# Three raw buffers and three a_lo slots, in a kernel that multiplies a streamed matrix in two parts

## The chip, the cores and the metric

The kernel runs on one core of a Trainium2 chip. The time is device microseconds of one launch; lower is better. Before the change the median of three runs is 1476.21 us (1475.77 to 1476.69). The names of the engines in the profile are PE (TensorE; PEld its weight loads), ACT (ScalarE), DVE (VectorE), POOL (GpSimd) and SP (SyncE, which here only issues loads).

## The reference, cut to what matters

Two graph layers over one dense 8192 x 8192 matrix `adj`; x is 8192 x 128.

```python
neigh = adj @ x
x = layernorm(x + (x @ W_self.T + neigh @ W_neigh.T + b0))
A_t = adj + eye(n)
D_inv = where(A_t.sum(axis=1) > 0, A_t.sum(axis=1) ** -0.5, 0)
x = layernorm(x + relu((D_inv[:, None] * A_t * D_inv[None, :]) @ (x @ W1.T + b1)))
```

## The kernel before

`adj` is cut into 16 x 16 tiles of 512 x 512, stored transposed, 1 MB each in fp32 (TILE = 2048 elements on each of 128 partitions). Every multiplication has the precision of three products: a tile is split into a_hi, its rounding to fp32r by ScalarE (`round_tile`, line 277), and a_lo = raw - a_hi by VectorE (`rest_of_tile`, line 431). The other operand is z (x projected by W_neigh) for the first layer or g (the first layer's result, scaled by D_inv) for the second, each as a hi and a lo part held for all 16 column blocks. TensorE then does eight high matmuls of 128 x 512 (a_hi with both parts of the operand, line 727) and four low ones (a_lo with the hi part, line 733).

The order of the tiles is the list STEPS, 392 steps, made on the host and walked by every engine in the same order. Letters: F is a tile used for the first layer only, D one used for both layers (high and low matmuls twice, banks acc and own), L one used for the second layer with a g that came later, X one of the last stage, in which 16 rows of the second layer are completed. Rows 0 to 15 of the first layer end at steps 15, 31, 47, 63, 83, 102, 120, 137, 160, 183, 205, 226, 254, 283, 313 and 341. The steps of rows 0 to 5, and of 8, 9 and 15 are

```
row 0 FFFFFFFFFFFFFFFF   row 1 FFFFFFFFFFDFFFFF   row 2 FFFFFFFFDFFFDFFF   row 3 FFFFFFDFFFDFFFDF
row 4 FFFFFFFFDLFDLFDLFDLF   row 5 FFFFFFFFDDDLFDLFDLF   (rows 6 and 7 begin with FFFFFFFF too, and end with DLF)
row 8 FFFFFFFFDLDLDLDLDLDLDLD   row 9 LFFFFFFFDDDLDLDLDLDLDLD   (rows 10 to 14: LFFFFFFD, LFFFFFD, LFFFFD, LFFFD, LLFFD and so on)
row 15 LFDDDDLDLDLDLDLDLDLDLDLDLDLD   then L and 49 X
```

In row 0 each step also brings a slice of x (`load_x`, 256 KB), which TensorE projects with four matmuls (`project_x`) and ScalarE and VectorE split into z_hi and z_lo (lines 264 and 390), each right behind its pass over the tile. At a row's end TensorE adds x (line 741) and transposes the sum (line 749), and VectorE measures it. In the last stage each of the 16 result rows needs on ScalarE a relu and a scaling, four pieces each, and on VectorE two additions and the statistics; GpSimd's queue brings spilled sums back and stores results.

What holds a tile back: SyncE issues load t into raw buffer t % RAW when s_lo counts t - RAW + 1, that is when a_lo(t - RAW) has been computed (line 242). ScalarE needs the landing, and a slot of a_hi that TensorE's high matmuls have left (line 273); VectorE needs a_hi(t), and a slot of a_lo that the low matmuls have left (line 427). TensorE needs a_hi(t) for the high and a_lo(t) for the low matmuls. SLOT and HELD give slot and former holder: two slots each until step FOUR = 328, after which the first half of g_hi's and g_lo's room, no longer used, gives two more.

Of the kernel before, what the change touches and what calls it, by code (L numbers as in the profile page):

```python
# [12 lines left out]
P = 128  # L13
F = 128
MB = 512
KC = MB // P
NB = 16
SB = 4
TILE = KC * MB
RAW = 4  # L20
STAGED = 4
LAST = F - 1
EPS = 1e-5
# [51 lines left out]
COUNT = len(STEPS)  # L75
# [8 lines left out]
SCALE = [7] * (NB - 1) + [6]  # L84


LAST_G = max(t for t, (kind, _, j) in enumerate(STEPS) if kind in "DL" and j < 2 * SB)
FOUR = LAST_G + 1 + (LAST_G + 1) % 2
SLOT = [t % 2 if t < FOUR else (t - FOUR) % 4 for t in range(COUNT)]
HELD = [max((u for u in range(t) if SLOT[u] == SLOT[t]), default=None) for t in range(COUNT)]  # L90
DIAGONAL = [t for t, (kind, i, j) in enumerate(STEPS) if kind in "LX" and i == j]


def two_layers(nc, tiles, x_t, w0_t, w1_t, b0, b1, eye, out):
    fp32, fp32r = mybir.dt.float32, mybir.dt.float32r
# [6 lines left out]
    def loads(t):  # L102
        return t // RAW + (t % RAW > 0)

# [16 lines left out]
    with ctx:  # L121
        def sb(name, shape, dt=fp32):
            return ctx.enter_context(nc.sbuf_tensor(name, shape, dt))

        def pb(name):
            return ctx.enter_context(nc.psum_tensor(name, [P, MB], fp32))

        def sem(name):
            return ctx.enter_context(nc.semaphore(name))
# [5 lines left out]
        z_lo = sb("z_lo", [P, NB, KC, F], fp32r)  # L135
        g_hi = sb("g_hi", [P, NB, KC, F], fp32r)
        g_lo = sb("g_lo", [P, NB, KC, F], fp32r)
        a_hi = sb("a_hi", [P, 2, KC, MB], fp32r)
        a_lo = sb("a_lo", [P, 2, KC, MB], fp32r)
        raw = sb("raw", [P, RAW * TILE + MB])  # L140
        acc_t = sb("acc_t", [P, MB])
        wide = sb("wide", [P, MB])
        h = sb("h", [P, MB])
        x1 = sb("x1", [P, MB])
        low_own = sb("low_own", [P, MB])
        low_late = raw[:, RAW * TILE:RAW * TILE + MB]
        wn_t = sb("wn_t", [P, F])
# [26 lines left out]
        sum_t = [acc_t, wide]  # L174
        h2 = [h_v, x1_v, chunked(low_own[:, :]), chunked(low_late)]

        def split(home, more, t):
            if SLOT[t] < 2:
                return home[:, SLOT[t], :, :]
            first = (SLOT[t] - 2) * SB  # L180
            return more[:, first:first + SB, :, :].rearrange("p j c f -> p j (c f)")

        a_hi_at = [split(a_hi, g_hi, t) for t in range(COUNT)]
        a_lo_at = [split(a_lo, g_lo, t) for t in range(COUNT)]

        acc0, acc1, own, ps_tr, late0, late1 = (pb(n) for n in ("acc0", "acc1", "own", "ps_tr", "late0", "late1"))
        acc = [acc0, acc1]
# [15 lines left out]
        s_zp, s_zh, s_z = sem("z_in_psum"), sem("z_hi_ready"), sem("z_ready")  # L203
        s_raw = [sem(f"raw_loaded{n}") for n in range(RAW)]
        s_diag = sem("one_added")
        s_hi, s_lo = sem("a_hi_ready"), sem("a_lo_ready")
        s_hifree, s_lofree = sem("a_hi_multiplied"), sem("a_lo_multiplied")
# [22 lines left out]
        def _(sp):  # L230
            def load_x(j):
                if j >= STAGED:
                    sp.wait_ge(s_zp, j - STAGED + 1)
                sp.dma_start(staged[j % STAGED], x_t[:, j * MB:(j + 1) * MB]).then_inc(s_xs[j % STAGED], 16)
# [3 lines left out]
            for t, (_, row, col) in enumerate(STEPS):  # L238
                if 0 < t < NB:
                    load_x(t)  # L240
                if t >= RAW:
                    sp.wait_ge(s_lo, t - RAW + 1)
                n = t % RAW
# [17 lines left out]
        def _(act):  # L261
# [5 lines left out]
            def round_tile(t):  # L267
                n = t % RAW
                act.wait_ge(s_raw[n], 16 * loads(t))
                if t in DIAGONAL:  # L270
                    act.wait_ge(s_diag, DIAGONAL.index(t) + 1)
                if HELD[t] is not None:
                    act.wait_ge(s_hifree, HELD[t] + 1)
                    act.wait_ge(s_lo, HELD[t] + 1)
                elif SLOT[t] >= 2:
                    act.wait_ge(s_lofree, LAST_G + 1)
                nc.scalar.activation(a_hi_at[t],  # L277
                                     raw[:, n * TILE:(n + 1) * TILE].rearrange("p (c m) -> p c m", c=KC),
                                     ACT.Copy).then_inc(s_hi, 1)
# [70 lines left out]
            for t in range(1, COUNT + 9):  # L350
                if t < COUNT:
                    round_tile(t)
                if t + 1 < NB:
                    round_z(t + 1)
                for row in ended0(t - 2):
                    copy_row(row)
                for row in owned(t - 2):
                    copy_own(row)
                for row in ended0(t - 3):
                    fetch_h(row)  # L360
                for k in ended1(t - 3):
                    if k < NB - 1:
                        relu(k)
                    else:
                        relu_last()
                for row in scaled(t - 1):
                    round_g(row)
                for k in ended1(t - 8):
                    if k < NB - 1:
                        finish(k)  # L370

        @block.vector
        def _(dve):
# [49 lines left out]

            def rest_of_tile(t):
                dve.wait_ge(s_hi, t + 1)
                if HELD[t] is not None:
                    dve.wait_ge(s_lofree, HELD[t] + 1)
                elif SLOT[t] >= 2:
                    dve.wait_ge(s_lofree, LAST_G + 1)
                n = t % RAW  # L430
                nc.vector.tensor_tensor(a_lo_at[t],  # L431
                                        raw[:, n * TILE:(n + 1) * TILE].rearrange("p (c m) -> p c m", c=KC),
                                        a_hi_at[t].bitcast(fp32), ALU.subtract).then_inc(s_lo, 1)
# [111 lines left out]
            for t in range(1, COUNT + 5):  # L545
                if t + 1 in DIAGONAL:
                    add_one(t + 1)
                if t < COUNT:
                    rest_of_tile(t)
# [351 lines left out]
```

## Time and profile before

| | us |
|---|---|
| median of 3 runs | 1476.21 |
| lowest, highest | 1475.77, 1476.69 |
| the profiled execution | 1479.34 |
| its span | 1477.5 |

The profiled execution ran with a mean granted TensorE clock of 0.997 of full. The span is from the first to the last instruction of the core; the trace's times are counted from its start. The page gives busy times and shares of the span. A wait is written "who <- whom: us in total, times, longest". The views of one line give, for DMAs, the time from issue to landing. SPq is the queue of SyncE.

### The profile page before, as it was taken

The numbers are of one execution on the slowest core, as the hardware profiler recorded it, in microseconds if no ns is written. First come the engines' busy times: TensorE is split into PE (matmuls) and PEld (weight loads), VectorE is DVE, ScalarE is ACT, GpSimd is POOL, SyncE is SP. The second block draws the span as 40 slices with busy tenths as digits, with TensorE's granted clock in tenths as the row PEclk, the third lists the DMA queues.
The fourth block names the chain that finished last, engine by engine and source line by source line (L and its number), as shares of the span: only waits on it lengthen the run. The fifth ranks groups of instructions, "written<-read, shape, count | busy, mean of one in ns | idle before, by whom it ended". The sixth has DMA issues, their size and how long they took to land.

```text
span 1477.5 us, 16370 instructions
## 1 busy us (share of the span) xinstructions
PE 1460.9 (99%) x6508; PEld 1197.1 (81%) x6508; DVE 1023.0 (69%) x897; ACT 833.4 (56%) x599; POOL 274.3 (19%) x269
## 2 busy tenths in 40 slices
PE   9999999999999999999999999999999999999996
PEld 7888888888888888788888888888888888888775
DVE  6888778677675866657574666665575556579997
ACT  5766656556463645445453554554554445557985
POOL 0022102022020202002020020010020022134874
PEclk9999999999999999999999999999999999999998
DMA  9999889888787877778686787787787779989995
GB/s 360 359 368 371 338 334 334 318 318 312 294 313 260 329 284 273 301 272 316 228 310 221 266 320 257 268 297 270 256 308 265 261 245 371 389 298 361 340 358 181
DMA packets 71052, 447.77 MB, mean 303 GB/s; under 512 B 8656, under 2 KB 9296, under 8 KB 20928
## 3 DMA queue, kind: packets, MB, share of 16 engines
q1 hardware_dynamic: 59872, 415.59, 76.0%
q0 software_dynamic: 11104, 31.14, 6.9%
q8 instruction: 51, 0.84, 0.2%
q14 instruction: 25, 0.20, 0.0%
HBM read 427.82 MB, written 18.61 MB: 302 GB/s over the span
## 4 chain that ended last, share of the span: by engine, by line
PE 87%; DVE 5%; DMA 4%; issue 2%; ACT 2%; POOL 1%; SPq 0%; DVEq 0%; ACTq 0%; POOLq 0%
PE acc L727 31%; PE acc L733 16%; PE own L727 15%; PE late L727 11%; PE own L733 7%; PE late L733 5%; DMA raw<-tiles 4%; DVE a_lo L431 2%; DVE g_lo L431 1%; ACT a_hi L277 1%; PE acc L741 1%; DVE stats L447 1%; PE ps_tr L749 0%; PE late L720 0%; ACT g_hi L277 0%
## 5 line engine op out<-in xcount | busy, mean ns | idle before, releaser
L431 DVE TENSOR_TENSOR a_lo<-raw,a_hi 128x2048 fp32r<-128x2048 f32 x359 | 821.0, 2289 | 422.6 <-ACT a_hi L277 421.0
L277 ACT ACTIVATE a_hi<-raw 128x2048 fp32r<-128x2048 f32 x359 | 688.2, 1918 | 564.7 <-PE own L727 318.3
L727 PE MATMUL acc<-a_hi,z_lo 128*128 128x512 f32 x1008 | 399.0, 396 | 1.3 <-ACT a_hi L277 1.3
L727 PE MATMUL acc<-a_hi,z_hi 128*128 128x512 f32 x1008 | 392.9, 390 | 0.0
L733 PE MATMUL acc<-a_lo,z_hi 128*128 128x512 f32 x1012 | 272.2, 391 | 0.5 <-DVE a_lo L431 0.5
L733 PEld LDWEIGHTS acc<-a_lo,z_hi 128*128 128x128 f32 x1012 | 189.2, 188 | 42.9 <-DVE a_lo L431 4.0
L727 PEld LDWEIGHTS acc<-a_hi,z_lo 128*128 128x128 f32 x1008 | 189.4, 188 | 42.4 <-issue 2.5
L727 PEld LDWEIGHTS acc<-a_hi,z_hi 128*128 128x128 f32 x1008 | 189.5, 188 | 40.0 <-issue 1.9
L727 PE MATMUL own<-a_hi,g_lo 128*128 128x512 f32 x492 | 191.8, 390 | 0.0
L727 PE MATMUL own<-a_hi,g_hi 128*128 128x512 f32 x492 | 191.5, 389 | 0.0
L727 PE MATMUL late<-a_hi,g_lo 128*128 128x512 f32 x332 | 132.3, 399 | 0.0
L733 PE MATMUL own<-a_lo,g_hi 128*128 128x512 f32 x492 | 132.0, 390 | 0.1
L727 PE MATMUL late<-a_hi,g_hi 128*128 128x512 f32 x332 | 129.4, 390 | 0.0
L733 PEld LDWEIGHTS own<-a_lo,g_hi 128*128 128x128 f32 x492 | 92.2, 188 | 20.3 <-DVE a_lo L431 1.3
L727 PEld LDWEIGHTS own<-a_hi,g_lo 128*128 128x128 f32 x492 | 92.4, 188 | 19.1
L727 PEld LDWEIGHTS own<-a_hi,g_hi 128*128 128x128 f32 x492 | 92.4, 188 | 19.0
L628 POOL DMA_DIRECT2D low_spill<-raw x23 | 20.3, 881 | 436.1 <-DVE raw L485 436.1
L733 PE MATMUL late<-a_lo,g_hi 128*128 128x512 f32 x332 | 88.8, 390 | 0.0
L431 DVE TENSOR_TENSOR g_lo<-raw,g_hi 128x2048 fp32r<-128x2048 f32 x32 | 72.9, 2282 | 5.6 <-ACT g_hi L277 5.6
L277 ACT ACTIVATE g_hi<-raw 128x2048 fp32r<-128x2048 f32 x32 | 61.2, 1916 | 24.9 <-DMA raw<-tiles 15.1
L727 PEld LDWEIGHTS late<-a_hi,g_lo 128*128 128x128 f32 x332 | 62.3, 188 | 14.5 <-issue 1.7
L727 PEld LDWEIGHTS late<-a_hi,g_hi 128*128 128x128 f32 x332 | 62.4, 188 | 14.3 <-issue 1.7
(166 smaller groups left out, 1037.2 us busy)
## 6 DMA issues: line engine op xcount, KB each, us to landing
raw<-tiles SPq DMA_DIRECT2D x391, 1024.0 KB, 6.0
low_spill<-raw POOLq DMA_DIRECT2D x24, 256.0 KB, 6.2
wide<-x_t POOLq DMA_DIRECT2D x16, 256.0 KB, 5.6
x_spill<-x POOLq DMA_DIRECT2D x16, 256.0 KB, 5.0
z_lo<-low_spill POOLq DMA_DIRECT2D x16, 256.0 KB, 8.7
low_spill<-low_own POOLq DMA_DIRECT2D x15, 256.0 KB, 5.9
z_hi<-x_spill POOLq DMA_DIRECT2D x15, 256.0 KB, 7.3
h<-x_t SPq DMA_DIRECT2D x4, 256.0 KB, 9.1
```

The costliest lines, as they stand in the source:

```text
L277: nc.scalar.activation(a_hi_at[t], raw[:, n * TILE:(n + 1) * TILE].rearrange("p (c m) -> p c m", c=KC), ACT.Copy).then_inc(s_hi, 1)
L431: nc.vector.tensor_tensor(a_lo_at[t], raw[:, n * TILE:(n + 1) * TILE].rearrange("p (c m) -> p c m", c=KC), a_hi_at[t].bitcast(fp32), ALU.s ...
L447: done = nc.vector.bn_stats(stats[:, room, c, :], from_h[:, c, :])
L628: pool.dma_start(low_spill[row, :, :], low_late, accum_op=ALU.add).then_inc(s_latest, 16)
L727: done = nc.tensor.matmul(bank[:, :], part[:, c, :], a_hi_at[t][:, c, :], start=first and c == 0 and part is lo, stop=False)
L733: done = nc.tensor.matmul(bank[:, :], hi[:, c, :], a_lo_at[t][:, c, :], start=False, stop=final and c == KC - 1)
L741: nc.tensor.matmul(acc[row % 2][:, :], ws_t[:, :], wide[:, :], start=False, stop=True).then_inc(s_row, 1)
```

## The change

RAW goes from 4 to 3, so a load waits for a_lo of the tile three before it. The semaphores, one for each raw buffer, and the room behind the buffers (low_late) follow. a_hi keeps two slots; a_lo gets three. Slot and holder are now worked out for a_hi and a_lo apart: LAST_G is 327, so a_hi uses two slots until step 328 and then four, a_lo three until step 330 and then five. The instructions of the engines, their order and their number stay as they are; what differs is which waits stand at which count and where a tile's data lie. On a partition the raw room shrinks by 8 KB and that of a_lo grows by 8 KB.

```diff
--- before.py
+++ after.py
@@ -17,7 +17,7 @@
 NB = 16
 SB = 4
 TILE = KC * MB
-RAW = 4
+RAW = 3
 STAGED = 4
 LAST = F - 1
 EPS = 1e-5
@@ -84,10 +84,23 @@
 SCALE = [7] * (NB - 1) + [6]
 
 
+
+HI_SLOTS, LO_SLOTS, MORE = 2, 3, 2
 LAST_G = max(t for t, (kind, _, j) in enumerate(STEPS) if kind in "DL" and j < 2 * SB)
-FOUR = LAST_G + 1 + (LAST_G + 1) % 2
-SLOT = [t % 2 if t < FOUR else (t - FOUR) % 4 for t in range(COUNT)]
-HELD = [max((u for u in range(t) if SLOT[u] == SLOT[t]), default=None) for t in range(COUNT)]
+
+
+def slots(own):
+
+    wide = LAST_G + 1 + -(LAST_G + 1) % own
+    return [t % own if t < wide else (t - wide) % (own + MORE) for t in range(COUNT)]
+
+
+def holders(slot):
+    return [max((u for u in range(t) if slot[u] == slot[t]), default=None) for t in range(COUNT)]
+
+
+HI, LO = slots(HI_SLOTS), slots(LO_SLOTS)
+HI_HELD, LO_HELD = holders(HI), holders(LO)
 DIAGONAL = [t for t, (kind, i, j) in enumerate(STEPS) if kind in "LX" and i == j]
 
 
@@ -135,8 +148,8 @@
         z_lo = sb("z_lo", [P, NB, KC, F], fp32r)
         g_hi = sb("g_hi", [P, NB, KC, F], fp32r)
         g_lo = sb("g_lo", [P, NB, KC, F], fp32r)
-        a_hi = sb("a_hi", [P, 2, KC, MB], fp32r)
-        a_lo = sb("a_lo", [P, 2, KC, MB], fp32r)
+        a_hi = sb("a_hi", [P, HI_SLOTS, KC, MB], fp32r)
+        a_lo = sb("a_lo", [P, LO_SLOTS, KC, MB], fp32r)
         raw = sb("raw", [P, RAW * TILE + MB])
         acc_t = sb("acc_t", [P, MB])
         wide = sb("wide", [P, MB])
@@ -174,14 +187,14 @@
         sum_t = [acc_t, wide]
         h2 = [h_v, x1_v, chunked(low_own[:, :]), chunked(low_late)]
 
-        def split(home, more, t):
-            if SLOT[t] < 2:
-                return home[:, SLOT[t], :, :]
-            first = (SLOT[t] - 2) * SB
+        def split(home, own, more, slot):
+            if slot < own:
+                return home[:, slot, :, :]
+            first = (slot - own) * SB
             return more[:, first:first + SB, :, :].rearrange("p j c f -> p j (c f)")
 
-        a_hi_at = [split(a_hi, g_hi, t) for t in range(COUNT)]
-        a_lo_at = [split(a_lo, g_lo, t) for t in range(COUNT)]
+        a_hi_at = [split(a_hi, HI_SLOTS, g_hi, slot) for slot in HI]
+        a_lo_at = [split(a_lo, LO_SLOTS, g_lo, slot) for slot in LO]
 
         acc0, acc1, own, ps_tr, late0, late1 = (pb(n) for n in ("acc0", "acc1", "own", "ps_tr", "late0", "late1"))
         acc = [acc0, acc1]
@@ -269,10 +282,10 @@
                 act.wait_ge(s_raw[n], 16 * loads(t))
                 if t in DIAGONAL:
                     act.wait_ge(s_diag, DIAGONAL.index(t) + 1)
-                if HELD[t] is not None:
-                    act.wait_ge(s_hifree, HELD[t] + 1)
-                    act.wait_ge(s_lo, HELD[t] + 1)
-                elif SLOT[t] >= 2:
+                if HI_HELD[t] is not None:
+                    act.wait_ge(s_hifree, HI_HELD[t] + 1)
+                    act.wait_ge(s_lo, HI_HELD[t] + 1)
+                elif HI[t] >= HI_SLOTS:
                     act.wait_ge(s_lofree, LAST_G + 1)
                 nc.scalar.activation(a_hi_at[t],
                                      raw[:, n * TILE:(n + 1) * TILE].rearrange("p (c m) -> p c m", c=KC),
@@ -423,9 +436,9 @@
 
             def rest_of_tile(t):
                 dve.wait_ge(s_hi, t + 1)
-                if HELD[t] is not None:
-                    dve.wait_ge(s_lofree, HELD[t] + 1)
-                elif SLOT[t] >= 2:
+                if LO_HELD[t] is not None:
+                    dve.wait_ge(s_lofree, LO_HELD[t] + 1)
+                elif LO[t] >= LO_SLOTS:
                     dve.wait_ge(s_lofree, LAST_G + 1)
                 n = t % RAW
                 nc.vector.tensor_tensor(a_lo_at[t],
```

## Rows read from the trace of the kernel before

**Rows 1.** The page, busy times: engine, busy us (share of span) x instructions.
```profile
PE 1460.9 (99%) x6508; PEld 1197.1 (81%) x6508; DVE 1023.0 (69%) x897; ACT 833.4 (56%) x599; POOL 274.3 (19%) x269
```
**Rows 2.** Waits of PE, 63 to 1300: who waited for whom, us, times, longest.
```profile
PE acc L727 <- ACT a_hi L277: 1.0, 1, 1.0
PE acc L733 <- DVE a_lo L431: 0.4, 2, 0.2
```
**Rows 3.** Waits of all engines and of SyncE's queue, whole span; columns as above.
```profile
DVE a_lo L431 <- ACT a_hi L277: 421.0, 271, 9.5
ACT a_hi L277 <- PE own L727: 318.3, 114, 3.6
...
ACT a_hi L277 <- DMA raw<-tiles: 27.6, 23, 3.4
...
SPq L249 <- DVE a_lo L431: 1216.5, 357, 11.5
```
**Rows 4.** Chain of waits, 108 to 125 and 385 to 398: start us, us, what.
```profile
114.11 1.81 PE acc L727 x8
115.93 0.91 PE acc L733 x4
116.83 0.86 PE acc L741 x2
...
120.46 0.44 PE ps_tr L749 x4
...
389.43 1.81 PE own L727 x8
...
394.87 1.81 PE own L727 x8
```
**Rows 5.** Windows, 1340 to 1454: length, busy per engine, clock, DMA share, GB/s.
```profile
core 0: us, PE busy (x) PEld busy (x) DVE busy (x) ACT busy (x) POOL busy (x), PEclk, DMA share, GB/s
1340.00:1454.00 114.00, 110.84 (x517) 87.10 (x517) 109.43 (x170) 97.59 (x137) 82.60 (x64) 1.00 0.94 346
```
**Rows 6.** Waits of all engines, 1340 to 1460.
```profile
ACT g_hi L277 <- DMA raw<-tiles: 7.5, 7, 2.3
ACT a_hi L277 <- DMA raw<-tiles: 5.7, 5, 2.2
...
PEld acc L733 <- DVE g_lo L431: 5.2, 8, 2.4
PEld acc L733 <- DVE a_lo L431: 4.3, 10, 0.6
```
**Rows 7.** The page, costliest groups: operation xcount | busy, mean ns | idle before.
```profile
L431 DVE TENSOR_TENSOR a_lo<-raw,a_hi 128x2048 fp32r<-128x2048 f32 x359 | 821.0, 2289 | 422.6 <-ACT a_hi L277 421.0
L277 ACT ACTIVATE a_hi<-raw 128x2048 fp32r<-128x2048 f32 x359 | 688.2, 1918 | 564.7 <-PE own L727 318.3
```
**Rows 8.** Timeline of ScalarE, one tile: start us, us, operation, idle before.
```profile
82.87 1.92 ACT L277 ACTIVATE a_hi<-raw 128x2048 fp32r<-128x2048 f32 x1 [0.80 <-PE acc L727]
```
**Rows 9.** Timeline of VectorE, the same tile.
```profile
84.83 2.29 DVE L431 TENSOR_TENSOR a_lo<-raw,a_hi 128x2048 fp32r<-128x2048 f32 x1 [0.41 <-ACT a_hi L277]
```
**Rows 10.** Line 249, 406 to 411: issue ns min/median/max, first to last start; landing.
```profile
L249 SPq DMA_DIRECT2D raw<-tiles x2: 327/328/328, 406.5 to 410.1; - x2
...
DMA to landing us min/median/max: 4.8/4.8/4.8
```
**Rows 11.** Line 249, 63 to 200: landing.
```profile
DMA to landing us min/median/max: 4.7/5.6/9.2
```
**Rows 12.** Line 249, 860 to 1300: landing.
```profile
DMA to landing us min/median/max: 4.7/5.5/9.8
```
**Rows 13.** Timeline of ScalarE and VectorE in row 0, the parts of a z.
```profile
18.88 0.60 ACT L264 ACTIVATE z_hi<-own 128x508 fp32r<-128x508 f32 x1 [1.35 <-PE own L720]
...
19.78 0.68 DVE L390 TENSOR_TENSOR z_lo<-own,z_hi 128x508 fp32r<-128x508 f32 x1
```
**Rows 14.** Line 249, 10 to 63: landing.
```profile
DMA to landing us min/median/max: 6.7/8.0/12.5
```
**Rows 15.** DMA issues: out<-in, queue, count, KB each, median us to landing.
```profile
x<-x_t SPq DMA_DIRECT2D x4, 256.0 KB, 8.8
```
**Rows 16.** Line 249, 1340 to 1454: issues and landing.
```profile
L249 SPq DMA_DIRECT2D raw<-tiles x34: 327/328/328, 1341.8 to 1452.6; - x34
DMA to landing us min/median/max: 5.6/7.2/9.0
```
**Rows 17.** Line 289, the copies of a row's sum: ns min/median/max, first to last start.
```profile
L289 ACT ACTIVATE acc_t<-acc,b_col x16: 667/690/690, 69.6 to 1306.6; 128x512 f32<-128x512 f32 x16
```

## The prediction

> **What bounds the kernel now.** I read the page's busy times first: TensorE is busy 1460.9 of 1477.5 us [rows 1]. Then TensorE's own waits: in the 1237 us from 63 to 1300 it waits 1.4 us for the two roundings together [rows 2]. So a change on another engine is worth nothing until it lets TensorE run dry, and the question is how much room stands behind it. The waits of the whole chip give the order behind TensorE: VectorE's a_lo waits for ScalarE's a_hi (421 us in all), ScalarE's a_hi waits for TensorE's high products, seldom for a load (27.6 us), and SyncE's loads wait for a_lo, 1216.5 us in 357 times [rows 3]. A load is thus held back only by the raw buffer that a_lo gives free, and nearly always arrives before it is wanted.
>
> A tile on TensorE: eight high matmuls 1.81 us and four low ones 0.91 us, 2.72 us for an F, L or X step (114.11, 115.93, 116.83 [rows 4]); a D step has both twice, 5.44 us (389.43 to 394.87 [rows 4]). A row's end adds 0.86 + 0.44 = 1.3 us (116.83 to 117.69, and 120.46 to 120.90). The last stage is another: from 1340 to 1454 VectorE is busy 109.43 of 114 us and TensorE 110.84 [rows 5], ScalarE waits 13.2 us for loads and weight loads wait 9.5 us for the low parts [rows 6]. There nothing has much room.
>
> **The change, part by part.**
>
> *The third a_lo slot.* It lets a_lo(t) start before low(t-2) has ended. But a_lo(t) needs a_hi(t), whose slot is given free by high(t-2), and which takes 1.92 us [rows 7]. The low matmuls after high(t-2) are over 0.91 us later, in a D step 1.81 us later: always before a_hi(t) is ready. No wait of VectorE's on TensorE's low matmuls for a slot shows among the waits (its 271 waits of [rows 3] are for a_hi). In the last stage it is five slots against four, and the same argument holds. Value 0. Could it gain? At most what the weight loads wait for low parts in the last stage, 9.5 us; I take nothing, since those wait for the subtraction's own turn, not its slot.
>
> *The raw buffer removed.* Load t is now issued when a_lo(t-3) is done, not a_lo(t-4). A buffer is held from the issue of its load over landing (L), rounding (1.92) and subtraction (2.29) [rows 7], with about 0.1 between them (rounding 82.87 + 1.92 = 84.79, subtraction at 84.83 [rows 8, 9]). So hold = L + 4.3, and the loads can't come faster than one in hold/3. L is 4.8 us for two loads issued 3.6 us apart [rows 10], and 5.6 in the median from 63 to 200, where loads queue behind each other [rows 11]. With three buffers fewer queue; I take 5.3, between the two. Then:
> - four buffers: (5.6 + 4.3)/4 = 2.48 us a tile, below TensorE's 2.72;
> - three buffers: (4.8 + 4.3)/3 = 3.03 at the least, 3.20 at 5.3, 3.40 at 5.9: above 2.72 by 0.31, 0.48, 0.68. Below the 5.44 of a D step.
>
> So stalls come where at least four short steps (F or L) stand in a row: a_hi(t) may start at the end of high(t-2), and its load was freed by the tile that started at the end of high(t-5), three steps earlier; 3 x 2.72 = 8.16 is less than 9.1 or more, while two short ones and a D (10.88) are enough up to L 6.6. Each run has 1.2 us of room (a_lo(t) is ready 4.3 us after the end of high(t-2), its first low matmul starts 0.91 + 2.72 + 1.81 = 5.44 after it) and mostly one row's end, 1.3 us more. A run of n short steps loses (n - 3) x excess - 2.5. From the step list of rows 1 to 15 the runs are 10, 13, 9, 9, 10, 10, 10, 10, 8, 7, 6, and shorter ones. At 0.48: 0.9, 2.3, 0.4, 0.4, 4 x 0.9, the others nothing: 8 us. At 0.31: 0.6 for the 13, so 1. At 0.68: 2.3, 4.3, 1.6, 1.6, 4 x 2.3, 0.9, 0.2: 20.
>
> *Late loads among D steps.* Single loads take up to 9.2 us [rows 11] and 9.8 [rows 12]. Four buffers bear 10.88 + 1.2 - 4.3 = 7.8 even in short steps, more with a D; three bear 5.1 in three short steps, 7.8 where one of the three is a D. Triples of F between two Ds stand three times in rows 2 and 3, and the median of 860 to 1300 is far under 7.8. I take some six exposures of half a us: 3 us, bounds 0 and 6.
>
> *Row 0.* Each step also rounds a z, 0.60 us on ScalarE and 0.68 on VectorE [rows 13], and a quarter-size x load shares SyncE's queue. Hold = L + 5.6, three buffers: 3.7 us a tile at L 5.5 (4.8 and a quarter of the 2.7 that a tile's bytes take at full rate), 4.1 at 6.7, the least of the stage now [rows 14]. TensorE takes 3.63 (2.72 and a projection of 0.91, four matmuls of the same pace). Excess 0.07 to 0.47 by 15 tiles is 1 to 7. The x load of the next step stands behind the raw load's wait on SyncE and is issued a step later too; it lands in 8.8 us in the median [rows 15] against about 9 us of room, so it may cost up to 3 more. I take 5, bounds 1 and 10.
>
> *The last stage.* From the first issue at 1341.8 to the last at 1452.6 are 33 intervals of 3.36 us [rows 16]: hold is 4 x 3.36 = 13.4, of which 7.2 landing, 4.3 the two passes, 1.9 waiting for the turns of the two busy engines. Three buffers: with L at its least, 5.6, and the rest as it is, (5.6 + 6.2)/3 = 3.93. Below, VectorE's own pace holds, about what it is (3.36), if the waiting for turns goes as the system holds fewer tiles. I take 3.65, the middle: 0.29 x 46 loads (the 49 X steps and an L, less the four loaded ahead) is 13 us, bounds 0 and 26. TensorE enters the stage with one loaded tile less, 3.4 us of work. 16 us, bounds 3 and 30.
>
> **Sum.** 8 + 3 + 5 + 16 = 32 us, bounds 5 (1 + 0 + 1 + 3) and 66. The profiled execution took 1479.3 (span 1477.5), so it becomes 1511; the median of the runs, 1476.2, is 3.1 lower, so 1508.
>
> The Trainium skill (DMA: Bandwidth & Descriptors, the section on the anatomy of one DMA) fits a DMA as about 2.0 us and its bytes at 436 GB/s, which for 1 MB is an estimate of 4.4 us; the trace's quickest here are 4.7 to 4.8. By that rule three buffers would give 2.9 us a tile, the runs would lose nothing, and the sum would be about 24.
>
> **The rivals.**
> - *Hidden anyway.* The loads don't wait for TensorE's sake at all (27.6 us of ScalarE's waits are loads' [rows 3]), so one buffer may be spare: then 1476, within 0.2%. Against it stands 8.16 < 9.1, by the trace's own shortest landing. The Trainium skill (Trainium Kernel Development and Optimization, Best Practices) asks for double buffering to overlap loads with compute; by it three buffers would be plenty. That holds while hold/3 is below a step, true here in D steps and not in F steps. Chance 0.05.
> - *Faster.* The mechanism is the a_lo slot: if in the last stage VectorE's subtraction waits for low(t-4) behind TensorE, and not for its turn, a fifth slot lets it run ahead and the 9.5 us of [rows 6] go: 1467, if L also falls so far with fewer loads in flight that the missing raw buffer is not felt. It decides from the point where a low slot frees later than a_hi is ready; in rows 0 to 15 that is never. 0.03.
> - *Only a few us.* Holds near the lower bounds, 5 to 10 us: 1484. For it: L 4.8 whenever the queue is empty. 0.12.
> - *Heavier.* If L stays where it is now (5.9 to 7.2) because other transfers and not the queue make it long, the runs give 20, the late loads 6, row 0 10 and the last stage 26 to 30: some 64 us, 1540. For it: medians of 5.5 even from 860 to 1300, where a load comes only every 4 us [rows 12] and should find an empty queue. 0.15.
> - The forecast itself, 10 to 50 us slower: 0.65.
>
> **How the numbers follow.** Range 1484 to 1540, which leaves out the two first rivals and half of the heavy one. About 0.2% (3 us) is what a measurement of this kernel tells from no change. Slower: 0.65 + 0.12 + 0.15 = 0.92, less 0.01 for the edge: 0.91. Same 0.06, faster 0.03.
>
> **What would show it.** ScalarE's a_hi waiting for DMA raw<-tiles should grow from 27.6 us to well over 150; TensorE waits appear at the ends of runs of F steps (row 1 from 75 us on, the head of rows 5 to 8), none in the D steps before 575; the landing median falls to about 5 in the middle and to 6 in the last stage; issue intervals in the last stage go from 3.36 to about 3.65; VectorE's waits for TensorE stay absent. The last of the 16 acc_t copies, now at 1306.6 [rows 17], comes some 16 us later. Wrong would be: a_lo starting before low(t-2) has ended anywhere; the last stage at 3.36 (its term falls); or TensorE stalls in D stretches (then L, not the queue, is long).

## The result and the profile after

The changed kernel takes 1534.14 us (median of 5 runs, 1528.79 to 1544.87) against 1476.69 (5 runs); the ratio is 1.0391, 95% interval 1.0368 to 1.0414, so 57.5 us slower by the medians. The profiled execution is the longest of the five, 1544.87 us with a span of 1543.1; against the profiled one of before (1479.34) it is 65.5 us longer. A second profiled execution, taken with the experiments, is 1534.65. The time now varies by about 1% from run to run, where the kernel before varied by 0.3%.

The page of the changed kernel, busy times and the costliest groups; the lines answer to [rows 1] and [rows 7]:

```profile
PE 1487.6 (96%) x6508; PEld 1195.0 (77%) x6508; DVE 1025.7 (66%) x897; ACT 834.9 (54%) x599; POOL 250.0 (16%) x269
...
L444 DVE TENSOR_TENSOR a_lo<-raw,a_hi 128x2048 fp32r<-128x2048 f32 x347 | 794.0, 2290 | 446.8 <-ACT a_hi L290 446.1
L290 ACT ACTIVATE a_hi<-raw 128x2048 fp32r<-128x2048 f32 x359 | 688.2, 1917 | 621.2 <-PE own L740 283.2
```

Same work, same pace: 1917 and 2290 ns a tile. VectorE's group counts 347 in place of 359 because the slots of the last steps moved, and 12 of its tiles now stand under other names. The weight loads are the better witness of TensorE's waiting, since the ends of matmuls are modelled: they are as many, but have 77% of a longer span.

The waits of the changed kernel (who waited for whom, us in all, times, longest), which answer to [rows 3]:

```profile
DVE a_lo L444 <- ACT a_hi L290: 446.1, 278, 4.6
...
ACT a_hi L290 <- DMA raw<-tiles: 199.1, 132, 4.9
...
ACT g_hi L290 <- DMA raw<-tiles: 47.8, 29, 5.2
...
PEld acc L746 <- DVE a_lo L444: 33.1, 55, 3.0
PEld acc L740 <- ACT a_hi L290: 27.9, 28, 2.9
```

Rounding now waits for a load 132 times, 199.1 us, where it was 23 times and 27.6. The weight loads wait 61.0 us for the two parts of a tile in the first layer's matmuls, where it was 9.7 (8.2 and 1.5). That is the new wait, and it isn't a side effect: TensorE waits for ScalarE, ScalarE for a landing, the landing for its issue, and the issue for a_lo three tiles back. The chain of waits of the changed kernel, from 377.5 on (start us, us, what), shows the loop bare, in the head of row 6 (steps 107 to 110):

```profile
377.48 7.25 DMA raw<-tiles
384.73 0.02 issue
384.75 1.92 ACT a_hi L290
386.67 0.02 issue
386.70 2.30 DVE a_lo L444
389.00 0.02 issue
389.02 6.64 DMA raw<-tiles
395.65 0.02 issue
395.68 1.92 ACT a_hi L290
397.60 0.02 issue
397.62 2.30 DVE a_lo L444
```

From one issue to the next into the same buffer are 389.02 - 377.48 = 11.5 us, for three tiles: 3.85 us a tile, where TensorE takes 2.72. Of the 11.5 no part is TensorE's.

Landings (line 262 is the load) of the changed kernel from 63 to 200, from 900 to 1340, and in the last stage, 1386 to 1505, with its issues; they answer to [rows 11], [rows 12] and [rows 16]:

```profile
DMA to landing us min/median/max: 4.6/5.1/8.0
...
DMA to landing us min/median/max: 4.7/5.4/9.2
...
L262 SPq DMA_DIRECT2D raw<-tiles x33: 327/328/328, 1387.7 to 1503.9; - x33
DMA to landing us min/median/max: 4.7/5.6/8.0
```

The medians fall, from 5.6, 5.5 and 7.2 to 5.1, 5.4 and 5.6, as they would if fewer loads queue behind each other. In the last stage 32 intervals take 116.2 us, 3.63 each, where they were 3.36.

When do the rows of the first layer end? The 16 copies of a row's sum in the changed kernel, first to last start (answers to [rows 17]):

```profile
L302 ACT ACTIVATE acc_t<-acc,b_col x16: 666/680/691, 73.4 to 1351.6; 128x512 f32<-128x512 f32 x16
```

Row 0 ends 3.8 us later than before (73.4 against 69.6), row 15 45.0 later (1351.6 against 1306.6). So of the 65.6 us by which the span grew, 3.8 are row 0's, 41.2 those of rows 1 to 15, and 20.6 what comes after. In the second profiled execution of the changed kernel (72.6, 1343.4, span 1532.9) they are 3.0, 33.8 and 18.6. Interval by interval of the copies in the first profile, rows 1 and 2 cost 5.5 and 5.8, row 3 only 0.2, rows 4 to 11 2.2 to 4.7 each, row 12 1.2, rows 13 to 15 nothing. Tile by tile, the ends of a_lo fall behind all along rows 1 and 2, and from row 4 on in about the first nine steps of a row, where its short steps stand.

### The profile page after: what moved, and what is told of

The parts are those of the page before. It is cut to its first block, busy times and chain, and to the rows that moved or that the text cites. A ratio compares the mean times of both kernels' runs of the same rounds, so it can differ in the third digit from the quotient of the medians.

```text
span 1543.1 us, 16369 instructions
## 1 busy us (share of the span) xinstructions
PE 1487.6 (96%) x6508; PEld 1195.0 (77%) x6508; DVE 1025.7 (66%) x897; ACT 834.9 (54%) x599; POOL 250.0 (16%) x269
## 4 chain that ended last, share of the span: by engine, by line
PE 55%; DMA 22%; DVE 13%; ACT 8%; issue 3%; SPq 0%; POOL 0%; DVEq 0%; ACTq 0%
DMA raw<-tiles 22%; PE acc L740 15%; PE own L740 12%; DVE a_lo L444 9%; PE late L740 9%; PE acc L746 8%; ACT a_hi L290 7%; PE own L746 6%; PE late L746 4%; DVE g_lo L444 1%; ACT g_hi L290 1%; DVE stats L460 1%; PE acc L754 0%; DVE raw L498 0%; DVE mean_var L463 0%
## 5 line engine op out<-in xcount | busy, mean ns | idle before, releaser
L444 DVE TENSOR_TENSOR a_lo<-raw,a_hi 128x2048 fp32r<-128x2048 f32 x347 | 794.0, 2290 | 446.8 <-ACT a_hi L290 446.1
L290 ACT ACTIVATE a_hi<-raw 128x2048 fp32r<-128x2048 f32 x359 | 688.2, 1917 | 621.2 <-PE own L740 283.2
L740 PE MATMUL acc<-a_hi,z_lo 128*128 128x512 f32 x1008 | 403.2, 400 | 17.1 <-ACT a_hi L290 16.7
L746 PE MATMUL acc<-a_lo,z_hi 128*128 128x512 f32 x1016 | 278.3, 396 | 6.7 <-DVE a_lo L444 6.0
L746 PE MATMUL own<-a_lo,g_hi 128*128 128x512 f32 x504 | 135.4, 390 | 0.6 <-DVE a_lo L444 0.2
L746 PEld LDWEIGHTS late<-a_lo,g_hi 128*128 128x128 f32 x340 | 63.8, 188 | 13.4
```

The lines of the kernel that those rows point to most:

```text
L290: nc.scalar.activation(a_hi_at[t], raw[:, n * TILE:(n + 1) * TILE].rearrange("p (c m) -> p c m", c=KC), ACT.Copy).then_inc(s_hi, 1)
L444: nc.vector.tensor_tensor(a_lo_at[t], raw[:, n * TILE:(n + 1) * TILE].rearrange("p (c m) -> p c m", c=KC), a_hi_at[t].bitcast(fp32), ALU.s ...
L740: done = nc.tensor.matmul(bank[:, :], part[:, c, :], a_hi_at[t][:, c, :], start=first and c == 0 and part is lo, stop=False)
L746: done = nc.tensor.matmul(bank[:, :], hi[:, c, :], a_lo_at[t][:, c, :], start=False, stop=final and c == KC - 1)
```

## The experiments

Theory after the result: the stalls are the loop of the raw buffers, (landing + rounding + subtraction)/3, and the third a_lo slot is worth nothing. Rivals: the a_lo slot or the places in memory matter; TensorE's slots were the bound; VectorE's side work at a row's head, and not the landing, makes the loop long; single late loads do it. Here are all eleven runs. Each ratio is against the kernel before, timed on the same chip; times of runs on different chips are compared through it.

**The changed kernel again.**

> The changed kernel once more, beside the others of this chip. Both theories: 1.036 to 1.042 of the kernel before, some 1530 to 1545 us.

Measured: 1538.79 us, ratio 1.0426 (1.0402 to 1.0449). Same as before within the intervals, at the upper edge of what was expected.

**The buffer alone.**

```diff
-HI_SLOTS, LO_SLOTS, MORE = 2, 3, 2
+HI_SLOTS, LO_SLOTS, MORE = 2, 2, 2
```

> Three raw buffers, but a_lo back at two slots: the removal of the buffer alone. Theory (the raw buffer's hold does it all, the third a_lo slot nothing): the same as the changed kernel, ratio 1.036 to 1.042. Rival (the a_lo slot gives something back, or costs something by where its data lie): the ratio differs from the changed kernel's by over 0.3%, either way.

Measured: 1532.81 us, ratio 1.0394 (1.0364 to 1.0424). The changed kernel has 1.0391 and 1.0426 in its two sets. The third a_lo slot changes nothing that this can tell, to about 0.4%. The 0.3% that the rival asked for is finer than these runs can settle, and so is the sign of the difference.

**The moment of the issue alone.**

```diff
-                if t >= RAW:
-                    sp.wait_ge(s_lo, t - RAW + 1)
+                if t >= 3:
+                    sp.wait_ge(s_lo, t - 2)
```

in the kernel before, with its four buffers.

> The kernel before with its four buffers and two slots in their places; only the wait of load t is for a_lo(t-3) in place of a_lo(t-4). Theory (the moment at which a load is issued does it): ratio 1.036 to 1.042, the same per-row growth, a_hi waits for DMA near 200 us. Rival (placement in memory, or the cycling through three buffers): 1.00 to 1.02.

Measured: 1538.23 us, ratio 1.0411 (1.0388 to 1.0434). The waits of this kernel:

```profile
ACT a_hi L277 <- DMA raw<-tiles: 211.7, 138, 5.1
```

138 waits and 211.7 us, as in the changed kernel (132, 199.1). The whole loss comes with one count in one wait, and with four buffers where they were. Placement in memory and the cycling through three buffers are out.

**The room to a_hi.**

```diff
-HI_SLOTS, LO_SLOTS, MORE = 2, 3, 2
+HI_SLOTS, LO_SLOTS, MORE = 3, 2, 2
```

> Three raw buffers, and the freed room given to a_hi (three slots) in place of a_lo (two). Theory: a_hi(t) can start one step sooner, so a_lo(t) has up to about 1 us more room ahead of its low matmuls; the hold of a raw buffer is unchanged. Each of some 11 stretches of short steps can save at most 1 to 1.5 us: ratio 1.027 to 1.036, 5 to 15 us less than the changed kernel. If the loop of the raw buffers is bound for whole rows and not only at their heads, nothing is saved: 1.036 to 1.042. Rival (TensorE's high slots were the bound): below 1.02.

Measured: 1525.51 us, ratio 1.0329 (1.0315 to 1.0342): 13 us less than the changed kernel on the same chip, inside what the theory gave. Of its waits:

```profile
ACT a_hi L290 <- DMA raw<-tiles: 463.4, 263, 7.8
```

Here the view needs care: rounding waits for loads over twice as long as in the changed kernel, and the kernel is faster. With a third slot ScalarE is ready a step sooner, so it stands at the load rather than at TensorE. The hold is about as long (its landings have a median of 5.2 us), so the likely gain is more room ahead of the matmuls for the same lateness; no run shows that apart.

**Light side work, three buffers and four.** The same edit to the changed kernel and to the kernel before:

```diff
-nc.vector.bn_stats(stats[:, room, c, :], from_h[:, c, :])
+nc.vector.bn_stats(stats[:, room, c, :], from_h[:, c, 0:8])
...
-nc.vector.tensor_copy(low_late, late[n % 2][:, :])
+nc.vector.tensor_copy(low_late[:, 0:32], late[n % 2][:, 0:32])
```

and in the same way `scale_g` and `normalise`, on 8 columns.

> The changed kernel with VectorE's side work of a row made small: statistics, scaling, normalising and the copy of the late bank each touch a few columns (8 of 128, 32 of 512); the rest of the values is left out. About 3.5 us less of VectorE's work stands in each row's head, and less in the last stage. Theory (side work between rounding and subtraction lengthens the holds): 10 to 20 us less than the changed kernel, 1512 to 1525. Rival (the holds are long by their landings): within 5 us of it outside the last stage.

> The kernel before (four buffers) with the same small side work on VectorE as in the changed kernel's light version (the same values are left out): how much the lighter work saves where buffers aren't short. Theory: TensorE bounds rows 0 to 15, so only the last stage gains, 0 to 7 us: 1469 to 1476. Then over half of the 12 us that the light version of the changed kernel saved is the shorter holds. Rival (the light work saves as much by itself): 1460 to 1466.

Measured: 1524.02 us, ratio 1.0333 (1.0309 to 1.0358), with three buffers; 1469.33, ratio 0.9954 (0.9940 to 0.9967), with four. With four it saves 7.2 us, just at the edge of the bounds given. With three it saves 14.8 against the changed kernel run again, 10.1 against its first set, so about half or more of the saving is had without any shortage of buffers, and what side work adds to the loss is 3 to 8 us (2 to 7 by the ratios). The expectation that over half of the 12 us saved was the shorter holds did not come true. By the profiles, rows 0 to 15 end 9.1 us sooner with three (1334.3 against 1343.4), 2.5 with four (1304.1 against 1306.6), which is 6.6 more. Against the first profile of the changed kernel (1351.6) it would be 14.8 more, so single profiles size this only roughly. The one buffer costs 1524.02 - 1469.33 = 54.7 us with the light work, against 57.5 and 61.9 with the full. As main cause the side work is out.

**Halves.** Each tile is loaded, rounded, subtracted and given free in two halves of 512 KB.

```diff
-                    sp.wait_ge(s_lo, t - RAW + 1)
+                    sp.wait_ge(s_loh, t - RAW + 1)
...
-                    sp.dma_start(raw[:, n * TILE:(n + 1) * TILE], tiles[row * NB + col, :, :]).then_inc(s_raw[n], 16)
+                    for h in range(2):
+                        if h == 1 and t >= RAW:
+                            sp.wait_ge(s_lo, t - RAW + 1)
+                        a = h * TILE // 2
+                        sp.dma_start(raw[:, n * TILE + a:n * TILE + a + TILE // 2],
+                                     tiles[row * NB + col, :, a:a + TILE // 2]
+                                     ).then_inc((s_rawh if h == 0 else s_raw)[n], 16)
```

and the two passes over [:, 0:2, :] and [:, 2:4, :], each half with its own semaphores (s_loh counts the first halves of a_lo).

> Three raw buffers, each loaded, rounded, subtracted and given free in two halves; 391 more instructions each on SyncE, ScalarE and VectorE. A half is held for a landing of some 3.5 to 4.5 us and half of each pass (1.0 + 1.2), 6 to 7 us in place of 10, well under three short steps (8.16). Theory (hold against three steps): the stalls of rows 1 to 15 go nearly all, 1478 to 1495. Rival (three buffers can't keep the queues full whatever the hold, or the halves' own cost, some 0.1 us a piece on a busy VectorE, eats it): 1515 or more.

Measured, with three buffers: 1493.41 us, ratio 1.0113 (1.0092 to 1.0135). Its copies of a row's sum, first to last:

```profile
L314 ACT ACTIVATE acc_t<-acc,b_col x16: 667/681/692, 68.3 to 1308.6; 128x512 f32<-128x512 f32 x16
```

Row 15 ends at 1308.6, 2.0 us after the kernel before and 34.8 before the changed one (its second profile), with the same three buffers. What stays, 1489.9 - 1308.6 = 181.3 against 170.9, is the last stage, where VectorE is full and the pieces cost: its halves take 1221 ns each, 2.44 us a tile in place of 2.29. Halves do two things at once: a piece is held for less time, and VectorE can begin on the first piece while ScalarE rounds the second. The next run leaves the passes whole and shortens the landing alone.

**Half the bytes.** In the changed kernel, which then leaves out half of each tile's data:

```diff
-                    sp.dma_start(raw[:, n * TILE:(n + 1) * TILE], tiles[row * NB + col, :, :]).then_inc(s_raw[n], 16)
+                    part = TILE if t < RAW + 1 else TILE // 2
+                    sp.dma_start(raw[:, n * TILE:n * TILE + part], tiles[row * NB + col, :, 0:part]
+                                 ).then_inc(s_raw[n], 16)
```

> The changed kernel, but from the fifth tile on only the first half of each tile is loaded (the other half of the buffer keeps old data; that part of the data is left out). Landing falls by 1.3 us or more, and loads no longer meet each other. Theory (hold = landing + 4.3 against 8.16): hold about 7.8, so rows 1 to 15 stall hardly, 1470 to 1485; what is left is the last stage's VectorE. Rival (it is VectorE's and ScalarE's side work and not the landing): still above 1505.

Measured: 1479.6 us, ratio 1.0024 (1.0012 to 1.0035). Landing and the rows' ends of this kernel:

```profile
DMA to landing us min/median/max: 3.4/3.7/10.6
...
L304 ACT ACTIVATE acc_t<-acc,b_col x16: 667/689/691, 69.4 to 1308.5; 128x512 f32<-128x512 f32 x16
```

3.7 + 4.3 = 8.0 is just under three short steps, 8.16, and the 45 us of rows 0 to 15 are gone but for 1.9. The side work is all there, and so are the three buffers and the whole passes. The landing is the term that decides. (Half the bytes also leave the other transfers more room; that is part of what shortens the landing.)

**Two buffers.** RAW = 2 and two slots each.

> Two raw buffers, two slots each: the law from the other side. Theory: hold/2, with landing 4.8 and few loads queued, is 4.55 to 4.7 us for every tile, and only D steps (5.44) after D steps hide it: 392 tiles by 4.6 to 4.9 gives 1800 to 1920 us. Rival (stalls come from single late loads, not from the loop): below 1700.

Measured: 1898.18 us, ratio 1.2858 (1.2828 to 1.2887; two runs). Its landings, and a window of a thousand us (busy us of PE, PEld, DVE, ACT, POOL with counts, then clock, DMA share, GB/s):

```profile
L262 SPq DMA_DIRECT2D raw<-tiles x391: 327/328/432, 4.0 to 1875.7; - x196
DMA to landing us min/median/max: 4.6/4.8/8.8
```

```profile
100.00:1100.00 1000.00, 862.82 (x3398) 649.13 (x3396) 534.23 (x410) 426.59 (x255) 71.09 (x100) 0.95 0.66 233
```

390 intervals of 4.80 us from first issue to last: twice that is 9.6, near 4.8 + 4.3 and the side work. The median landing falls with the number of buffers: over the whole span it is 6.0 with four, 5.4 with three and 4.8 with two, which suggests that above 4.8 the median is mostly loads behind loads.

**Four buffers in halves.**

> Four raw buffers in halves: the shorter hold where nothing was short. Theory: rows 0 to 15 are TensorE's and gain nothing; the last stage, where VectorE is full, pays for the extra pieces (some 0.1 us each on 50 tiles) and gains from loads coming sooner: 1474 to 1482, no gain beyond 0.2%. Rival (loads still cost four buffers something): below 1473.

Measured: 1470.77 us (1470.68 to 1471.68), ratio 0.9965 (0.9953 to 0.9978). The theory's interval missed; the rival named beside it held. This is faster than both kernels, by 5.8 us over the kernel before:

```profile
L301 ACT ACTIVATE acc_t<-acc,b_col x16: 668/681/691, 68.6 to 1302.7; 128x512 f32<-128x512 f32 x16
```

Rows 0 to 15 end 3.9 us sooner (1302.7 against 1306.6) and what comes after takes 166.2 in place of 170.9. So four whole buffers seem to have cost something; but whether the shorter hold or the earlier start on each tile gives the gain, no run separates. The rows' part is also partly that one execution: the profiled one of the kernel before is 2.8 us above its median, 2.0 of the 3.9 us fall in row 9, and there the light version with four whole buffers is 2.0 us sooner too. One such place is in the chain of waits of the kernel before, just after row 8's end:

```profile
583.82 8.48 DMA raw<-tiles
592.30 0.02 issue
592.32 1.92 ACT a_hi L277
```

8.48 + 4.3 is 12.8, more than four short steps (10.9) and the room.

**Halves with three a_hi slots.** The three-buffer halves with slots 3 and 2.

> Three raw buffers in halves, and three slots for a_hi with two for a_lo, which fits the same memory. The two gains together: the halves' 1493, less up to half of the 11 us that the third a_hi slot gave with whole tiles. Theory: 1483 to 1492. If the halves left only the last stage's VectorE, the slot gives nothing: 1490 to 1496. It would beat both kernels only below 1473.

Measured: 1490.36 us, ratio 1.0097 (1.0081 to 1.0112), against 1.0113 (1.0092 to 1.0135) with slots 2 and 3. No difference is shown. The time lies in both of the intervals given (1483 to 1492, and 1490 to 1496), so the run doesn't decide between a small gain and none.

## Why the prediction came out as it did

The time lies inside the range (1484 to 1540), though the first profiled execution (1544.87) doesn't, and the mechanism is the one forecast; the size isn't: 32 us were forecast, 57.5 came by the medians and 65.5 by the profiles (55.3 by the second). One term was sized at about a quarter of what it measured.

1. *The third a_lo slot, 0.* Held, to 0.4% (the buffer alone: 1.0394). VectorE waits for no low matmul's slot in the changed kernel either. Up to step 329 no a_lo starts before low(t-2) has ended, as forecast. From step 330 on, where there are more slots, some do, also in row 15, which the prediction had excluded: 14 in the kernel before, by up to 7.9 us, 3 in the changed one, by up to 0.6 (8 by up to 1.9 in its second profile). There the argument for 0 does not hold; that the slot was worth nothing rests on the run without it.
2. *Hold = L + 4.3, and a tile in hold/3.* Held: 11.5 us in the chain above, 8.0 with half the bytes, 9.6 with two buffers. The run that moved only the count in SyncE's wait shows that nothing else of the change takes part.
3. *Row 0, 5 us.* Measured 3.8 and 3.0. The 2.7 us that this term gives for a tile's bytes has no row beside it; loads that stand in the queue land 2.5 us apart (2.49, 2.49 and 2.46 at steps 168 to 171 of the kernel before), which would change the term by a few tenths of a us.
4. *The last stage, 16 us, at 3.65 a tile.* Measured 3.63 a tile, and 20.6 and 18.6 us.
5. *The runs of short steps, 8, and late loads, 3.* This step failed: 41.2 us (33.8 in the second profile) against 11, outside even the upper bounds of 20 and 6 together. Two things in it were wrong. The landing: 5.3 was taken as typical, and the medians agree (5.1, 5.4), but stalls are made where it is long, not where it is typical. In the head of row 6 it is 7.25 and 6.64, and of the 56 tiles of rows 4 to 12 that were rounded as soon as they landed, at most 0.15 us after, I get a mean of 6.3 us from issues and landings one by one, against 5.2 of the others. Choosing the tiles so favours long landings; the first eight steps of each of these rows, waited for or not, have a mean of 5.9 against 5.3 of the rest. With 5.9 the prediction's own sum gives 20 for the runs, with 6.3 (an excess of 0.81) some 28. So the landing is not all of it. And the credit: each run was given 2.5 us of room, 1.2 ahead of the low matmuls and 1.3 of the row's end. But the row's end brings VectorE and ScalarE their side work just there, worth 3 to 8 us of the loss by the light versions, and a D step between runs gives back only what three steps have over a hold: 10.88 - 9.9 in rows 1 to 3, where the mean landing is 5.6 (10.88 is two short steps and a D). Without any credit the sum would be 33 at 5.3 and 47 at 5.9; the two profiles lie between. How much of the miss is the landing and how much the credit, no run separates.
6. *What would show it.* Rounding's waits for loads over 150 us: 199.1. No stalls in D steps before 575: wrong. In the D steps 44, 62 and 129 the weight loads wait 1.3, 1.1 and 1.8 us for a_hi, each time right behind three or more F steps; the prediction had named that as the sign that the landing is long. But the F steps have most: of the weight loads' waits for the parts of a tile in rows 0 to 15, 42.5 us are before F and 9.2 before D steps. The last copy some 16 us later: wrong, 45.

The estimate from the page DMA: Bandwidth & Descriptors of the Trainium skill (4.4 us a load, so no loss in the runs and a sum of 24) is below what was measured: the quickest landings of whole tiles are 4.6 us. Its section on the anatomy of one DMA gives that fit for DMAs that GpSimd issues, and these loads are SyncE's. The rival built on double buffering (Trainium Kernel Development and Optimization, Best Practices), that three buffers would be plenty, is out by the 1.0391, and two buffers cost 1.2858. By the halves and the half bytes one can say when three do: when a buffer's hold is under three steps.

Of the rivals, *hidden anyway*, *faster* and *only a few us* are out. *Heavier* (1540, chance 0.15) came nearer the time than the likeliest case did, and half of its reason stands. It needed landings that stay at 5.9 to 7.2, and the medians fell; but it named other transfers as what makes a landing long, and the traces go that way.

I set each load of the changed kernel beside the greater of 4.8 us and what was left of the load before it plus 2.75. This is how far the landings were above that on average, by what else was in flight between issue and landing (a transfer of GpSimd's, a fetch of instructions on queue q8), and how many were over 1.2 us above:

| in flight beside the load | loads | mean above, us | over 1.2 us | mean, second profile |
|---|---|---|---|---|
| neither | 146 | 0.13 | 9 | 0.05 |
| a fetch | 46 | 0.47 | 7 | 0.50 |
| a transfer of GpSimd's | 151 | 0.68 | 35 | 0.68 |
| both | 47 | 1.17 | 21 | 1.08 |

So 56 of the 72 latest loads had a transfer of GpSimd's beside them. These transfers stand where the short steps do: 48 of the 72 first loads of rows 4 to 12 (eight a row) have one, 38 of the 119 others. No run took the transfers or the fetches away, so that they cause the lateness is likely and not shown.

## What to carry to other kernels

A buffer of a stream is held from the issue of its load to the end of its last reader; divide that hold by the number of buffers and set it beside the step of the engine that bounds, over as many consecutive short steps as there are buffers, and with the long landings of that stretch, not the median of the kernel. Look there for other queues' transfers, too. An average over long and short steps hides the loss. A shorter hold can stand in for a buffer: with halved pieces rows 0 to 15 end within 2.0 us of the kernel with four buffers. Its price here is in the last stage, so that the whole went from 1.039 to 1.011 in the same memory; with four buffers the same halving gave 0.9965.

## What the hardware showed beyond that

TensorE's granted clock is lower where TensorE stands often. It is 0.95 of full in the two-buffer kernel's window above, where TensorE is busy 862.82 of 1000 us; in the same window of the kernel before it is 1.00, with 998.75 us busy. The levels are 2.4 and 1.2 GHz, so 0.95 is a mean with about a tenth of the time at the lower one. In the changed kernel it is 0.992 over the span, from a few short stretches; the windows 625 to 635, 715 to 725 and 1380 to 1390 each have 0.83. What this adds to the waits is not separated by any run.

And the spread: the changed kernel repeats less well, 1528.79 to 1544.87 in five runs, where four buffers gave 1475.77 to 1479.53. That is not so of every kernel that waits: the two runs with two buffers differ by 3.0 us. The longer of two profiled executions lost 8 us more in rows 0 to 15, at the same number of instructions.
